# Shared-plus-routed expert layer: the down product of every other routed chunk as three fp32r passes

## The edit

For routed chunks 2, 4, 6, 8, 10 and 12 the fp32 down product becomes three fp32r passes into the same bank. GpSimd splits the weights of these chunks into high and low parts ahead of the stage, where it already splits w1 and w3. ScalarE copies h to its high part in fp32r (`high`), and VectorE subtracts that from h to get the low part (`low`). Both are issued two steps after the chunk's own multiplication, in the step in which the down product of the chunk is issued.

```diff
+L1_SPLIT = list(range(2, L1_CH, 2))
...
+    t["w2h"], t["w2l"] = sb("w2h", [P, len(L1_SPLIT), P], F32R), sb("w2l", [P, len(L1_SPLIT), P], F32R)
+    split_down = t["w2"][:, L1_SPLIT[0]:L1_SPLIT[-1] + 1:2, :]
...
-                 [], [(t[k][:], t[k + "h"][:], t[k + "l"][:]) for k in ("w1", "w3")])
+                 [], [(t[k][:], t[k + "h"][:], t[k + "l"][:]) for k in ("w1", "w3")] + [(split_down, t["w2h"][:], t["w2l"][:])])
...
+        hh, hl = sb("hh", [P, 2, T4], F32R), sb("hl", [P, 2, T4], F32R)
...
+            def high(g, j):
+                k = g % CH
+                if k not in L1_SPLIT:
+                    return
+                act.wait_ge(s("hidden_ready").sem, s("hidden_ready").at(RC * j + k - L1_ROUTED + 1))
+                nc.scalar.activation(hh[:, g % 2, :], h[:, g % 2, :], ACT.Copy).then_inc(s("h_high").sem, 1)
...
                         bias(i * BODY + g, g)
+                        if g > 1 or not first:
+                            high((g - 2) % BODY, j - 1 if k < 2 else j)
                         if g or not first:
                             silu(i * BODY + g - 1, (g - 1) % BODY)
...
                 if k < L1_ROUTED:
                     pe.wait_ge(s("hidden_act").sem, s("hidden_act").at(n + 1))
+                elif k in L1_SPLIT:
+                    c = L1_SPLIT.index(k)
+                    pe.wait_ge(s("h_low").sem, s("h_low").at(SC3 * j + c + 1))
+                    for wp, hp in ((w2l, hh), (w2h, hl), (w2h, hh)):
+                        ins = nc.tensor.matmul(psO[:], wp[:, c, :], hp[:, g % 2, :], start=False, stop=k == CH - 1 and wp is w2h and hp is hh)
+                    ins.then_inc(s("hidden_down").sem, 1)
+                    return
...
+            def low(g, j):
+                k = g % CH
+                if k not in L1_SPLIT:
+                    return
+                dve.wait_ge(s("h_high").sem, s("h_high").at(SC3 * j + L1_SPLIT.index(k) + 1))
+                nc.vector.tensor_tensor(hl[:, g % 2, :], h[:, g % 2, :], hh[:, g % 2, :], ALU.subtract)\
+                    .then_inc(s("h_low").sem, 1)
...
                         multiply(n, g)
+                        if g > 1 or not first:
+                            low((g - 2) % BODY, j - 1 if k < 2 else j)
                         if g or not first:
                             weigh(n - 1, (g - 1) % BODY, j if k else j - 1)
```

More of the change, by code:

```diff
@@ L96 @@
     "k_proj", "k_high", "kmax", "kmax_ready", "stacked0", "stacked1", "stacked2", "stacked3", "mP_zeroed", "v_zeroed", "v_proj", "k_spread", "k_ready", "max_T", "max_ready",
-    "ones_row", "hidden_down", "w3_scales", "w3_steps", "var_half", "rstd_half", "nb_ready", "xn_act", "xn_dve", "scale_ready", "x_scaled",
+    "ones_row", "hidden_down", "h_high", "h_low", "w3_scales", "w3_steps", "var_half", "rstd_half", "nb_ready", "xn_act", "xn_dve", "scale_ready", "x_scaled",
     "gate_int", "gated", "gs_scaled", "o_made", "o_scaled", "o_int", "spread0", "spread1", "spread2", "spread3", "scores_T", "bv_ready", "bv_proj",
@@ L1339, in layer1_ffn @@
         oT = sb("oT", [P, T4])
+        hh, hl = sb("hh", [P, 2, T4], F32R), sb("hl", [P, 2, T4], F32R)
+        w2h, w2l = wt["w2h"], wt["w2l"]
+        SC3 = len(L1_SPLIT)
         w.update(ln_buffers(sb))
@@ L1448, in _ @@
             silu(ITERS * CH - 1, BODY - 1)
+            high(BODY - 1, ITERS - 1)
             store_out(ITERS - 1)
@@ L1652, in _ @@
             weigh(ITERS * CH - 1, BODY - 1, ITERS - 1)
+            low(BODY - 1, ITERS - 1)
             add(ITERS - 1)
@@ L1657, in layer1_ffn @@
                       gate_logits=2 * n1, gate_exp=n1, gate_ready=n1, gate_T=n1, gate_parts=n1, hidden=n1 * CH, hidden_b=n1 * CH,
-                      hidden_mul=n1 * CH, hidden_act=n1 * CH, hidden_ready=n1 * RC, hidden_down=n1 * CH, ffn_outT=n1,
+                      hidden_mul=n1 * CH, hidden_act=n1 * CH, hidden_ready=n1 * RC, hidden_down=n1 * CH, ffn_outT=n1, h_high=SC3 * n1, h_low=SC3 * n1,
                       routes_kept=16 * n1, spread0=16 * n1, spread1=16 * n1, spread2=16 * E * n1,
```

## The program it belongs to

```python
scores = jax.nn.softmax(xf @ gate_w.T, axis=-1)
_, idx = lax.top_k(scores + gate_b, 2)
w = jnp.take_along_axis(scores, idx, axis=-1)
rw = jnp.zeros((T, E)).at[jnp.arange(T)[:, None], idx].add(w)
h = jax.nn.silu((jnp.einsum('td,edh->teh', xf, w1) + b1) * (jnp.einsum('td,edh->teh', xf, w3) + b3))
y = jnp.einsum('te,ted->td', rw, jnp.einsum('teh,ehd->ted', h, w2) + b2)
z = _expert(xf, sw1, sb1, sw3, sb3, sw2, sb2)      # the shared expert, same form
return (y + z).reshape(shape)
```

## The kernel as it stood

| | |
|---|---|
| time, median of 3 runs | 1713.32 us (1711.6 to 1716.37) |
| profiled execution, span | 1710.9 us |
| TensorE (PE) busy over the span | 1494.7 us, 87% |
| VectorE (DVE) busy over the span | 1201.3 us, 70% |
| ScalarE (ACT) busy over the span | 880.9 us, 51% |
| down products, line 1495, 128 rows deep | 192 records, 98.4 us, mean 595 ns |
| up products, line 1480 | from 447.7 to 707.3 us (first and last start) |

### Its profile

One profiled execution on the slowest core, in us unless ns is written; L12 is line 12 of the kernel. 1 busy time (PEld: TensorE's weight loads), 2 busy tenths in 40 slices (PEclk: granted clock), 3 DMA queues, 4 the chain that ended last, 5 costly groups with the idle time before them and its releaser, 6 DMA issues. The chain is left out here.

```text
span 1710.9 us, 24871 instructions
## 1 busy us (share of the span) xinstructions
PE 1494.7 (87%) x8213; PEld 1042.7 (61%) x8213; DVE 1201.3 (70%) x2586; ACT 880.9 (51%) x1574; POOL 179.5 (10%) x172
## 2 busy tenths in 40 slices
PE   6999989888699999988979999999999988979407
PEld 5777775555466666566647867756766655545106
DVE  3889875786577676556756576767686567767895
ACT  2656643776366666565632333333333237747893
POOL 2111011112000000111410000000000011130000
PEclk9999999999899999999999999999999999989758
DMA  4000000411113112051202333443344321200001
GB/s 175 1 1 1 0 1 15 115 46 38 56 56 112 57 56 107 23 169 50 57 13 100 144 138 115 173 164 133 124 173 173 147 51 46 52 19 1 0 0 50
DMA packets 37902, 126.19 MB, mean 74 GB/s; under 512 B 10269, under 2 KB 13597, under 8 KB 26782
## 3 DMA queue, kind: packets, MB, share of 16 engines
q1 hardware_dynamic: 37790, 124.78, 21.4%
HBM read 103.38 MB, written 2.49 MB: 62 GB/s over the span
## 5 line engine op out<-in xcount | busy, mean ns | idle before, releaser
L1016 DVE TENSOR_REDUCE mP_a<-psY_a 128x8 f32<-128x512 f32 x192 | 128.2, 688 | 99.8 <-PE psY_a L842 99.6
L760 ACT ACTIVATE probs_a<-psX_a 128x512 f32<-128x512 f32 x192 | 109.0, 595 | 128.6 <-PE psX_a L869 127.8
L1842 ACT ACTIVATE xsh_f<-xs_f 128x512 fp32r<-128x512 f32 x128 | 79.9, 631 | 162.3 <-DVE xs_f L2085 162.2
L1947 PE MATMUL psX_f<-xs_f,wo_f2w 128*128 128x512 f32 x256 | 120.2, 601 | 6.8 <-ACT rwT_f L1831 4.7
L1594 DVE SCALAR_TENSOR_TENSOR g_f<-psU_f,cols_f1w,t_f 128x512 f32<-128x512 f32 (+1 forms) x104 | 78.0, 750 | 61.1 <-ACT t_f L1410 59.3
L1495 PE MATMUL psO_f<-h_f,w_f1w 128*128 128x512 f32 x192 | 98.4, 595 | 0.4 <-DVE h_f L1606 0.4
L1410 ACT ACTIVATE t_f<-psU_f,cols_f1w 128x512 f32<-128x512 f32 (+1 forms) x104 | 71.2, 685 | 52.8 <-PE psU_f L1480 52.1
L869 PE MATMUL psX_a<-xs_a,ks_a 128*128 128x256 f32 x384 | 86.5, 325 | 13.3 <-ACT xs_a L749 13.3
L842 PE MATMUL psY_a<-ks_a,xs_a 96*128 96x256 f32 x384 | 94.3, 347 | 3.5 <-DMA xs_a<-ql_a 1.8
L2089 DVE TENSOR_TENSOR xsl_f<-xs_f,xsh_f 128x512 fp32r<-128x512 f32 x128 | 87.8, 686 | 7.7 <-ACT xsh_f L1842 6.2
L1023 DVE RECIPROCAL heads_a<-psV_a 128x256 f32<-128x256 f32 x48 | 83.9, 1748 | 12.4 <-PE psV_a L882 12.4
(11 more groups left out here) (439 smaller groups left out, 3943.6 us busy)
## 6 DMA issues: line engine op xcount, KB each, us to landing
spread_f<-f_routes SPq DMA_DIRECT2D x16, 1024.0 KB, 5.9
wq_f2w<-f_routes SPq DMA_DIRECT2D x16, 1024.0 KB, 4.7
wk_f2w<-f_routes SPq DMA_DIRECT2D x16, 1024.0 KB, 4.7
wv_f2w<-f_routes SPq DMA_DIRECT2D x16, 1024.0 KB, 4.7
ring_f2w<-f_routes SPq DMA_DIRECT2D x16, 1024.0 KB, 4.8
xs_a<-qh_a SPq DMA_DIRECT2D x168, 64.0 KB, 2.0
xs_a<-ql_a SPq DMA_DIRECT2D x84, 64.0 KB, 2.0
xs_a<-probs_a SPq DMA_DIRECT2D x36, 64.0 KB, 2.0
```

Source lines behind the costliest of these rows:

```text
L760: nc.scalar.activation(probs[:, b % 2, g, :, :], psX[g % 2][:].rearrange("p (e t) -> p e t", e=2), ACT.Exp, scale=float(dv) ** -0.5).then_ ...
L1016: nc.vector.tensor_reduce(mP[:, b % 2, h // 2, col:col + 8], psY[h % 2][:].rearrange("p (h k) -> p h k", h=8), axis=AX.X, op=ALU.max).then ...
L1842: nc.scalar.activation(xsh[:, e % RING, :], xs[:, e % RING, :], ACT.Copy).then_inc(s("x_high").sem, 1)
L1947: nc.tensor.matmul(psX[:], wo[:, e, :], xs[:, e % RING, :], start=e == 0, stop=e == E - 1)\
```

## A guess before measuring

TensorE was taken to bound the stage; per group, about 3.6 us of waits against 1.0 us saved gave a net loss of 2.5 us, or 18 us over seven groups. Forecast: 1731 us, 1716 to 1743, slower 0.86.

## Measured

The kernel now needs 0.78% more time.

| | before | after |
|---|---|---|
| time, median | 1715.17 us (1711.6 to 1716.9, 5 runs) | 1727.1 us (1722.27 to 1730.01, 5 runs) |
| ratio to before | | 1.0078, 95% interval 1.0058 to 1.0098 |
| profiled execution, span | 1710.9 us | 1720.5 us |
| the layer, first up product to last `oT` store | 264.3 us | 279.0 us |

The kernel became slower by 0.78%. The last line is read from the starts of line 1480 (after: 1498), weight loads included, and of the `oT` stores: 447.6 to 711.9, and 446.4 to 725.4 us. The layer grew by 14.7 us, the span by 9.6 us. From the last `oT` store to the end, where nothing was changed, the eight profiles of this case took between 994 and 1003 us, so the layer's own rows say more about the cause than one span does.

The account below looks back on a forecast made before the run.

Parts of the forecast that it names:

- TensorE's saving: Down products of split chunks: three fp32r passes, 0.69 us against 0.86 us, save 0.16 us each, 1.0 us per group.
- The prediction's first sentence: In one group of 512 tokens TensorE bounds the stage, busy 30.22 of 31.00 us at the full 2.4 GHz.
- the wait for the low part: At split products TensorE waits for VectorE's subtraction, queued behind a later multiplication; about 3.6 us per group.
- three other places: Where the exponential holds ScalarE, where routes are transposed, and behind the layernorm: TensorE waits some 0.7 us each.
- the seven other groups: The seven groups that carry a next group's front, each charged with a net loss of 2.5 us.
- The remark that the product should have been moved later: Copy and subtraction come between the weighing and the down product, without the product being moved later.
- 2.5 us per group and 18 us in all: Net loss: 3.6 us of waits against 1.0 us saved, in each of seven groups.
- the 3.6 us that it used: Sum of TensorE's waits per group: 1.6 us, three of some 0.7 us, up to 0.2 us at other chunks.
- the four places that it named: Router's steps on VectorE (1.6 us wait); exponential on ScalarE, transposing of routes, behind the layernorm (some 0.7 us each).
- The weight split on GpSimd: Splitting the weights lies ahead of the stage and was given no cost.
- The rival of the prediction: Waits below 1 us per group, as delays let VectorE catch up; saving wins, 1708 us; chance of faster 0.06.

## Afterwards

### Why the prediction was right in its direction and wrong in its mechanism

**The cause of the loss.** A group of 512 tokens takes 13 steps, one for each chunk of hidden rows, and in the queues of these steps stands the front of the next group: layernorm, router, choice of experts. From one group's layernorm statistics to the next one's is one loop; it took 32.7 us before and 34.6 us after. The split puts three of its instructions where this loop has no room for them: the copy of chunk 4 on ScalarE between the exponential and the table load for silu, the subtraction of chunk 6 on VectorE in the router's stretch, and the subtraction of chunk 12 ahead of the normalisation, beside an instruction of GpSimd that takes longer for it (the last part). With these three chunks split and the others left in fp32, the kernel took 1.0092 times the time before (1.0073 to 1.0111), as much as with all six (1.0078, 1.0058 to 1.0098); with the other three chunks split it took 1.0001 times (0.9981 to 1.0022). VectorE was busy for 25.1 us per loop in both, so neither the sum of the added work nor a cost of every split chunk explains it. The three were moved together; which of them costs what is read from traces: the stretches that hold them grew by 0.54, 0.53 and 0.59 us when the copies and subtractions were made and nothing read them.

ScalarE's timeline shows the copy of chunk 4, first the kernel before, then after the change:

```profile
564.78 0.23 ACT L1401 ACTIVATE ex_f<-lg_f 128x32 f32<-128x32 f32 x1 [0.97 <-DVE lg_f L1567]
564.92 0.67 ACT L1410 ACTIVATE t_f<-psU_f,cols_f1w 128x512 f32<-128x512 f32 x1
565.61 1.28 ACT L1419 ACT_TABLE_LOAD   x1
566.90 0.63 ACT L1419 ACTIVATE act_h_f<-g_f 128x512 f32<-128x512 f32 x1
```

```profile
569.31 0.23 ACT L1409 ACTIVATE ex_f<-lg_f 128x32 f32<-128x32 f32 x1 [0.81 <-DVE lg_f L1592]
569.45 0.67 ACT L1418 ACTIVATE t_f<-psU_f,cols_f1w 128x512 f32<-128x512 f32 x1
570.02 0.62 ACT L1434 ACTIVATE hh_f<-h_f 128x512 fp32r<-128x512 f32 x1
570.65 1.28 ACT L1427 ACT_TABLE_LOAD   x1
571.95 0.63 ACT L1427 ACTIVATE act_h_f<-g_f 128x512 f32<-128x512 f32 x1
```

In the kernel before, the table load followed on the bias at once. Now the copy stands between them, silu of chunk 5 comes 0.5 us later after the exponential (2.64 us against 2.12), and VectorE, which waits for it before it goes on with the router, idles. That loop is why a free VectorE elsewhere did not help.

**TensorE's saving.** The prediction took 0.16 us from each product and 1.0 us from each group. The product does fall from 0.86 to 0.69 us when nothing makes it wait, but in the changed kernel, which waits for the low part, it took 0.78 to 0.81 us. With the three passes alone, without copies and subtractions, the loop fell only from 32.72 to 32.08 us, 0.64 us, because the stretch from the shifted logits to the multiplication of chunk 9 stayed at 10.3 us: there VectorE and ScalarE set the pace before the change already. The time was 0.9942 of before (0.9925 to 0.9959). The prediction's first sentence, that TensorE bounds the stage, holds for some two thirds of the loop; the busy share from which it was read does not show this, since over the whole loop TensorE was busy for 31.92 of 32.70 us.

**The step that failed: the wait for the low part as the loss.** The prediction summed TensorE's waits at the split products, 1.6 us at chunk 6 and about 0.7 us each at three other places. In the trace TensorE waits 1.40 us at chunk 6, 0.56 us behind the layernorm, 0.37 us at the exponential, and some 0.3 us where the routes are transposed (an estimate: that product starts 0.69 us after the transposition instead of 0.43). But in the loop these waits were for the most part a symptom. With the parts still made and TensorE no longer waiting for them, the time was 1.0077 of before (1.0054 to 1.0099), not told apart from the change (1.0078). TensorE then stood for 1.38 us at an up product, which needs a multiplication that the same queue makes late, and the stretch with the longest wait, from the weighing of chunk 5 to the multiplication of chunk 9, took 7.94 us with the wait and without it. With the parts made and all products in fp32 the time was 1.0077 too (1.0055 to 1.0099). In the layer's rows, one profile of each kernel, the wait had a part of 5.3 us (279.0 us with it, 273.7 without), against 14.2 us that the copies and subtractions brought (273.7 less 259.5 us with the passes alone) and 4.8 us that the passes saved. Half of the 5.3 us lies in the last group, for which there is no next front: from its first multiplication to the last `oT` store it took 30.9 us before, 33.1 after, and 30.4 with the parts made but not awaited. There the wait is the loss; the prediction had counted it in the seven other groups only. The remark that the product should have been moved later names a cure for the lesser term.

**The size.** 2.5 us per group and 18 us in all were forecast; the loop grew by 1.86 us, and the median by 12 us. The waits as the prediction lists them add up to between 3.7 and 4.1 us per group, not to the 3.6 us that it used. Of the four places that it named, three are those of the cause, for another reason: chunk 6, the exponential and the layernorm. At the fourth, where the routes are transposed, little was lost: with chunks 2, 8 and 10 split and 4, 6 and 12 not, the stretch from the multiplication of chunk 9 to the next statistics grew from 9.44 to 9.64 us, shorter products gave 0.17 us back ahead of the shifted logits, and the loop was as before. The weight split on GpSimd, to which the prediction gave nothing, took 2.7 us ahead of the layer, with GpSimd idle for 33 us behind it. That the forecast came near is luck as far as the number goes, since the terms that it summed are not what the loop lost. TensorE's waits and the loop's growth both follow from the late queues, which may be why they are of like size; no run tests that.

**The rival of the prediction**, that TensorE's delays would give VectorE time to catch up and the saving would win, did not happen: the front's steps stand in the same queues, and they are delayed with everything else.

### What to carry to other kernels

Before moving work from a full engine to emptier ones, follow the loop from one iteration to the next through all the queues and look where that engine's queue is on the loop: 3.7 us more on an engine that was busy 23.2 of 32.7 us cost 1.9 us, while half the work at other places of the same queues cost no more than its shorter products gave back. A long wait in the trace says who came last, and without it the next one may show up close by: here 1.40 us for the low part became 1.38 us for a multiplication. A run that keeps the work and drops the wait, and one that keeps the amount of work and moves it to another place, tell cause from symptom.

### What the runs showed of the hardware

GpSimd's power for the layernorm (128 x 4 numbers) takes 1.01 us in the kernel before, with the three passes alone and with only chunks 2, 8 and 10 split, and 2.04 to 2.08 us wherever the subtraction of chunk 12 is issued while it runs. The timeline before and after:

```profile
553.24 0.74 DVE L1594 SCALAR_TENSOR_TENSOR g_f<-psU_f,cols_f1w,t_f 48x512 f32<-48x512 f32 x1
553.37 1.01 POOL L183 TENSOR_TENSOR rstd_f<-vareps_f,mhalf 128x4 f32<-128x4 f32 x1 [31.71 <-DVE vareps_f L169]
554.42 1.11 DVE L175 TENSOR_SCALAR xn_f<-x_sb,mean_f,rstd_f 128x128 f32 x4 [0.43 <-POOL rstd_f L183]
```

```profile
557.26 0.74 DVE L1619 SCALAR_TENSOR_TENSOR g_f<-psU_f,cols_f1w,t_f 48x512 f32<-48x512 f32 x1
557.39 2.08 POOL L183 TENSOR_TENSOR rstd_f<-vareps_f,mhalf 128x4 f32<-128x4 f32 x1 [32.48 <-DVE vareps_f L169]
557.93 0.67 DVE L1639 TENSOR_TENSOR hl_f<-h_f,hh_f 128x512 fp32r<-128x512 f32 x1
559.50 1.12 DVE L175 TENSOR_SCALAR xn_f<-x_sb,mean_f,rstd_f 128x128 f32 x4 [0.91 <-POOL rstd_f L183]
```

The multiplication, which reads one input from PSUM, runs beside it in both; the subtraction, which reads both from SBUF, is what is new. The normalisation starts 2.24 us after the multiplication instead of 1.18, although the subtraction takes only 0.67 us: VectorE idles for 0.91 us behind the subtraction, until GpSimd is done. With the copies and the subtraction ahead of bias and multiplication in each step, the subtraction began 0.14 us before GpSimd's instruction, that took 1.42 us, and the way from the statistics to the logits was back at 9.50 us, against 9.48 before and 10.16 with the change. By these rows most of what this stretch gained is GpSimd's (an estimate: with GpSimd done in time, the normalisation after the change could start at 558.6 instead of 559.50 us, which is 3.0 us after the statistics, and with the other order it starts 3.2 us after them); no run took this by itself.

The Trainium skill, page "SBUF — State Buffer", section "Who interferes with whom", says that a VectorE instruction with two SBUF inputs contends with a GpSimd instruction that reads SBUF. The trace agrees with that (2.08 against 1.01 us). The same page of the Trainium skill, section "SBUF: two separate sides", has whichever of the two starts first keep the shared ports for its whole instruction while the other one waits. Here GpSimd's instruction began first, at 557.39 against 557.93 us, and it was the one that took longer, so on this point the measurement decides, as far as spans of GpSimd can be read.
